# Two layers of cross-attention and a routed feed-forward: note cells reset early, staged tiles refilled at other steps, adds ahead of weight splits, and batch 0 of the attention operands kept in SBUF

## What was changed

- The sorted rows' note cells are reset at steps 4 to 6 of the feed-forward instead of 16 to 18, together with the copy into the spare rows of the output.
- The staging tiles are refilled at steps 19 to 24 instead of 20 to 26, in other groups; the notes are read back at steps 25 to 27 instead of 27 to 29, and the last expert's weights are loaded at steps 24 to 26, its first matrix in two halves, instead of at step 19.
- In the routed steps GpSimd issues the add of block k-3 before it splits the weights of block k, instead of after it. Only the last layer waits for its last add; layer 1 waits for layer 0's adds where it loads `x`. For that `y` and the adds' semaphores live in the whole program.
- In layer 0, `prep` writes `a` and `v` of batch 0 straight into the SBUF tiles that `attend` reads, with one more ScalarE copy for each head, one more VectorE copy for every second head, and a DMA from SBUF to SBUF for the others; their stores and their loads at the start of `attend` fall away.

The diff, cut to its core:

```diff
 # prep
+        STORED = range(0 if kept is None else 1, B)
+        A_STORES = 16 * len(STORED) * 2
...
-                    for b in range(B):
+                    if kept is not None:
+                        sp.dma_start(kept[1][S:P, (g * HG + heads.start) // 2], v_st[0:S, par, 0, heads.start + 1]
+                                     ).then_inc(s_vstored[par], 16)
+                    for b in STORED:
                         sp.dma_start(v_d[b, ...
...
+                    if kept is not None:
+                        h = g * HG + u
+                        act.activation(kept[0][:, :, h * S:(h + 1) * S], unit[:, :, 0], ACT.Copy)
+                    act.activation(a_st[:, par, :, STORED.start:, u * S:(u + 1) * S], unit[:, :, STORED.start:],
                                    ACT.Copy).then_inc(s_acopy, 1)
...
+                    if kept is not None and u % 2 == 0:
+                        dve.tensor_scalar(kept[1][0:S, (g * HG + u) // 2], unit_ps[0:S, 0, 0:D], maskcol[0:S, 0:1],
+                                          None, ALU.mult)
                     dve.tensor_tensor(v_st[:, par, :, u, :], unit_ps[:, 0, :].rearrange("p (a n) -> p a n", a=2),
...
 # attend
-            load_a(0)
-            if normed:
+                load_a(0)
                 sp.wait_ge(s_wqlo[1], 2)
-            load_v(0)
+                load_v(0)
+            if kept:
+                for i in range(PARTS):
+                    sp.sem_inc(s_araw[i], 16)
+                    sp.sem_inc(s_vraw[i], 16)
...
 # feed_forward
-STAGE_AT = {RANK_STEP + 3: (3, 4, 5), RANK_STEP + 4: (6,), RANK_STEP + 5: (7, 8), RANK_STEP + 6: (9, 10),
-            RANK_STEP + 7: (11, 12), RANK_STEP + 8: (13, 14), RANK_STEP + 9: (15,)}
-RESET_STEP, NOTE_STEP = NT, RANK_STEP + 10
+STAGE_AT = {RANK_STEP + 2: (3, 4), RANK_STEP + 3: (5, 6, 7), RANK_STEP + 4: (8, 9), RANK_STEP + 5: (10, 11, 12),
+            RANK_STEP + 6: (13, 14), RANK_STEP + 7: (15,)}
+RESET_STEP, NOTE_STEP = 4, RANK_STEP + 8
...
-                if n == RANK_STEP + 2:
-
+            def last_expert(n):
+                late = n - NOTE_STEP + 1
+                if late in (0, 1):
+                    half = slice(late * KC // 2, (late + 1) * KC // 2)
                     sp.wait_ge(s_blocks, 1)
-                    sp.dma_start(w_gu[:, SECOND_SLOT], gu[SECOND_SLOT]).then_inc(s_experts, 16)
+                    sp.dma_start(w_gu[:, SECOND_SLOT, half], gu[SECOND_SLOT][:, half]).then_inc(s_experts, 16)
+                if late == 2:
                     sp.wait_ge(s_dlo, 2 * FC)
                     load_down(SECOND_SLOT, s_experts, SECOND_SLOT)
...
             for k in range(MAX_BLOCKS):
-                gu_low(k + 2)
                 if k == 3:
...
                 if k >= 3:
                     add_rows(k - 3)
+                gu_low(k + 2)
             for k in range(MAX_BLOCKS - 3, MAX_BLOCKS):
                 add_rows(k)
-            pool.wait_ge(s_add, 16 * MAX_BLOCKS)
+            if last:
+                pool.wait_ge(s_add, 16 * MAX_BLOCKS)
...
 # program
                     def early(sp):
+                        if layer == 1:
+                            sp.wait_ge(s_add[0], 16 * MAX_BLOCKS)
                         for t in range(TB):
```

More of the change, by code:

```diff
@@ L99, in matmul3, with prep @@
     return pe.matmul(out, lo_w, hi_x, start=False, stop=stop)
-def prep(nc, tag, kv_heads, ctx_t, wk, wv, wq_t, wo, gq, gk, mask, a_d, v_d, early):
+def prep(nc, tag, kv_heads, ctx_t, wk, wv, wq_t, wo, gq, gk, mask, a_d, v_d, early, kept=None):
     normed = gq is not None
@@ L273, in _ @@
             for par in range(2):
-                act.sem_inc(s_astored[par], STORES)
+                act.sem_inc(s_astored[par], A_STORES)
             def squares(g):
@@ L292, in a_copies @@
                     act.wait_ge(s_aunit, HG * g + u + 1)
-                    act.activation(a_st[:, par, :, :, u * S:(u + 1) * S],
-                                   unit_ps[:, 1, :].rearrange("p (c b s) -> p c b s", c=KC, b=B),
+                    unit = unit_ps[:, 1, :].rearrange("p (c b s) -> p c b s", c=KC, b=B)
+                    if kept is not None:
+                        h = g * HG + u
+                        act.activation(kept[0][:, :, h * S:(h + 1) * S], unit[:, :, 0], ACT.Copy)
+                    act.activation(a_st[:, par, :, STORED.start:, u * S:(u + 1) * S], unit[:, :, STORED.start:],
                                    ACT.Copy).then_inc(s_acopy, 1)
@@ L307, in step @@
                     squares(g + 1)
-                act.wait_ge(s_astored[par], STORES * (i + 1))
+                act.wait_ge(s_astored[par], A_STORES * (i + 1))
                 a_copies(g, par, range(1))
@@ L321, in _ @@
             for par in range(2):
-                act.wait_ge(s_astored[par], STORES * (NG // 2 + 1))
+                act.wait_ge(s_astored[par], A_STORES * (NG // 2 + 1))
         @block.vector
@@ L425, in wq_staged, with attend @@
     return (a_raw, v_raw)[n // 2][:, n % 2 * KC * 512:(n % 2 + 1) * KC * 512].rearrange("p (c n) -> p c n", c=KC)
-def attend(nc, tag, x, s_x, a_raw, v_raw, s_wqraw, x_in, x_out, xn_out, a_d, v_d, mask, ident, s_ident,
-           zero_rows=None):
+def attend(nc, tag, x, s_x, a_raw, v_raw, s_wqraw, x_in, x_out, xn_out, a_d, v_d, mask, ident, s_ident, y2,
+           zero_rows=None, kept=False):
     normed = s_wqraw is not None
@@ L457, in attend @@
         p_lo = sb("p_lo", [P, NQ, P], F32R)
-        y = sb("y", [P, D])
+        y, xn2 = y2[:, 0], y2[:, 1]
         mv2 = sb("mv2", [P, 2])
         rstd2 = sb("rstd2", [P, 1])
-        xn2 = sb("xn2", [P, D])
         if normed:
@@ L592, in step @@
                 sp.wait_ge(s_y, t + 2)
-                sp.dma_start(x_out[bass.ds(t * P, P), :], y[:]).then_inc(s_store, 16)
+                sp.dma_start(x_out[bass.ds(t * P, P), :], y).then_inc(s_store, 16)
                 sp.wait_ge(s_xn2, t + 1)
-                sp.dma_start(xn_out[bass.ds(t * P, P), :], xn2[:]).then_inc(s_keep, 16)
+                sp.dma_start(xn_out[bass.ds(t * P, P), :], xn2).then_inc(s_keep, 16)
             tiles(sp, step, not normed)
@@ L841, in add_output @@
                 dve.wait_ge(s_store, 16 * (t + 1))
-                dve.tensor_tensor(y[:], x[:, j, :], o_ps[:], ALU.add).then_inc(s_y, 1)
+                dve.tensor_tensor(y, x[:, j, :], o_ps[:], ALU.add).then_inc(s_y, 1)
             def result_norm(t):
                 dve.wait_ge(s_y, t + 2)
-                moments(dve, s_ln2, 3 * t, y[:], stats[:], mv2[:], carrier[:])
+                moments(dve, s_ln2, 3 * t, y, stats[:], mv2[:], carrier[:])
                 dve.wait_ge(s_rstd2, t + 1)
                 dve.wait_ge(s_keep, 16 * (t + 1))
-                dve.tensor_scalar(xn2[:], y[:], mv2[:, 0:1], rstd2[:, 0:1], ALU.subtract, ALU.mult).then_inc(
+                dve.tensor_scalar(xn2, y, mv2[:, 0:1], rstd2[:, 0:1], ALU.subtract, ALU.mult).then_inc(
                     s_xn2, 1)
@@ L1041, in tile_at, with feed_forward @@
     return n % NT
-STAGE_AT = {RANK_STEP + 3: (3, 4, 5), RANK_STEP + 4: (6,), RANK_STEP + 5: (7, 8), RANK_STEP + 6: (9, 10),
-            RANK_STEP + 7: (11, 12), RANK_STEP + 8: (13, 14), RANK_STEP + 9: (15,)}
-RESET_STEP, NOTE_STEP = NT, RANK_STEP + 10
+STAGE_AT = {RANK_STEP + 2: (3, 4), RANK_STEP + 3: (5, 6, 7), RANK_STEP + 4: (8, 9), RANK_STEP + 5: (10, 11, 12),
+            RANK_STEP + 6: (13, 14), RANK_STEP + 7: (15,)}
+RESET_STEP, NOTE_STEP = 4, RANK_STEP + 8
 assert NOTE_BLOCKS * 3 == MAX_BLOCKS
-def feed_forward(nc, tag, x_in, x_mid, x_out, xn_d, gate_t, sorted_d, gu, dn, ident, s_ident):
+def feed_forward(nc, tag, x_in, x_mid, x_out, xn_d, gate_t, sorted_d, gu, dn, ident, s_ident, y, s_add, last):
     with ExitStack() as ctx:
@@ L1070, in feed_forward @@
         res = sb("res", [P, 2, D])
-        y = sb("y", [P, 2, D])
         xT = sb("xT", [P, 2, KC, P], F32R)
@@ L1141, in feed_forward @@
         s_spare = sem("spare")
-        s_add = sem("add")
         s_rawgu = [sem(f"rawgu{c}") for c in range(KC)]
@@ L1230, in weights_loaded @@
             elif v == 2 and what == 0:
-                eng.wait_ge(s_experts, 48 * E)
+                eng.wait_ge(s_experts, 48 * E + 16)
             elif v == 0:
@@ L1309, in step @@
                         s_notes, 16)
+                last_expert(n)
             load_rows(0)
@@ L1776, in program @@
         s_ident = sem("ident")
+        y = sb("y", [P, 2, D])
+        s_add = [sem(f"add{i}") for i in range(2)]
         for layer, x_in, x_att, x_mid, x_out in ((0, x, x1, x2, x3), (1, x3, x4, x5, out)):
@@ L1798, in program @@
                     prep(nc, f"p{layer}", 8 * (layer + 1), ins["ctx_t"], w("wk"), w("wv"), w("wq_t"), w("wo"), gq, gk,
-                         mask, a_d, v_d, early)
+                         mask, a_d, v_d, early,
+                         kept=None if layer else (a_raw[:].rearrange("p (c n) -> p c n", c=KC),
+                                                  v_raw[:].rearrange("p (q n) -> p q n", q=NQ)))
```

(6 more changed lines are left out.)

## The program it belongs to

```python
x = x + L0_xattn(layernorm(x), ctx, mask, Wq, Wk, Wv, Wo)
x = x + L0_ffn(layernorm(x), gate, gate_up, down, shared_gate_up, shared_down)
x = x + L1_xattn(layernorm(x), ctx, Wq, Wk, Wv, Wo, gq, gk)      # as L0, q and k with an RMS norm
x = x + L1_ffn(layernorm(x), gate_w, w1, w2, w3, sw1, sw2, sw3)

def xattn(x, ctx):
    q, k, v = x @ Wq, ctx @ Wk, ctx @ Wv                          # per head
    return softmax(q @ k.T * scale, masked) @ v @ Wo

def ffn(x):
    p = softmax(x @ gate.T); w, i = top_k(p, 2)
    y = sum over the 2 chosen experts e of w_e * (silu(x @ g_e.T) * (x @ u_e.T)) @ d_e.T
    return y + (silu(x @ sg.T) * (x @ su.T)) @ sd.T
...
```

## Where the time went without the edit

| | |
|---|---|
| median of 3 runs | 1937.68 us (1937.2 to 1940.07) |
| the profiled execution's own time / its span | 1941.79 us / 1940.1 us |
| TensorE (PE) busy | 1739.8 us, 90% of the span |
| VectorE (DVE), ScalarE (ACT), GpSimd (POOL) busy | 1152.2, 862.8, 789.2 us |
| mean granted TensorE clock | 0.955 of full speed |
| TensorE's waits, by the releaser: `m_xt_ps` for the DMA of `m_src` | 23.5 us in 4 waits, the longest 9.2 |
| `t_xt_ps` for DVE `t_xn` | 27.3 us in 3 waits, the longest 11.9 |
| `m_gu_ps` for POOL `m_gu_lo` | 6.7 us in 2 waits, the longest 3.3 |

### Its profile

The page is one execution under the profiler, slowest core; times in us unless marked ns, Lnnn a source line. Parts: engine busy times, 40 slices in busy tenths (PEclk is TensorE's granted clock), DMA queues, the critical chain, the costliest instruction groups (busy, mean ns, idle before and its releaser), DMA issues. The chain is left out here.

```text
span 1940.1 us, 27648 instructions
## 1 busy us (share of the span) xinstructions
PE 1739.8 (90%) x9014; PEld 1512.6 (78%) x9014; DVE 1152.2 (59%) x1761; ACT 862.8 (44%) x1393; POOL 789.2 (41%) x535
## 2 busy tenths in 40 slices
PE   7759999699989999966858999999869998999995
PEld 5547877599978999954637888888769997899995
DVE  2269996335428888843546555555433542888884
ACT  1233331223217999951233232323122322799994
POOL 0033432200245888840006353535220034688884
PEclk9979999799989999987989999999989999999998
DMA  8965541677873444438862313130067787244443
GB/s 273 298 216 172 190 166 66 211 269 251 253 261 68 80 77 80 85 44 287 245 191 89 121 38 124 37 115 27 22 224 265 249 260 253 66 77 81 84 78 44
DMA packets 196036, 292.76 MB, mean 151 GB/s; under 512 B 34978, under 2 KB 86818, under 8 KB 193570
## 3 DMA queue, kind: packets, MB, share of 16 engines
q1 hardware_dynamic: 125762, 200.81, 31.4%
q0 software_dynamic: 16480, 37.37, 10.6%
q10 hardware_dynamic: 53664, 52.97, 8.8%
HBM read 176.16 MB, written 115.45 MB: 150 GB/s over the span
## 5 line engine op out<-in xcount | busy, mean ns | idle before, releaser
L1701 POOL TENSOR_TENSOR m_gu_lo<-m_w_gu,m_gu_hi 128x704 fp32r<-128x704 f32 x164 | 286.9, 1750 | 345.2 <-ACT m_gu_hi L1432 344.8
L97 PE MATMUL m_gu_ps<-m_gu_hi,m_xT 128*128 128x352 f32 (+1 forms) x1136 | 382.4, 337 | 6.7 <-POOL m_gu_lo L1701 6.7
L98 PE MATMUL m_gu_ps<-m_gu_lo,m_xT 128*128 128x352 f32 (+1 forms) x1136 | 370.4, 326 | 0.0
L99 PE MATMUL m_gu_ps<-m_gu_hi,m_xT_lo 128*128 128x352 f32 (+1 forms) x1136 | 370.1, 326 | 0.0
L1432 ACT ACTIVATE m_gu_hi<-m_w_gu 128x704 fp32r (+1 forms) x328 | 259.0, 791 | 27.5 <-PE m_gu_ps L99 21.3
L1527 DVE TENSOR_TENSOR m_gu_lo<-m_w_gu,m_gu_hi 128x704 fp32r<-128x704 f32 x164 | 195.5, 1193 | 62.4 <-ACT m_gu_hi L1432 61.8
L97 PEld LDWEIGHTS m_gu_ps<-m_gu_hi,m_xT 128*128 128x128 f32 x1136 | 216.8, 191 | 13.0 <-issue 7.4
L98 PEld LDWEIGHTS m_gu_ps<-m_gu_lo,m_xT 128*128 128x128 f32 x1136 | 217.0, 191 | 5.5
L99 PEld LDWEIGHTS m_gu_ps<-m_gu_hi,m_xT_lo 128*128 128x128 f32 x1136 | 216.3, 190 | 0.0
L97 PE MATMUL m_y_ps<-m_d_hi,m_hT 128*128 128x512 f32 x426 | 168.9, 397 | 10.7 <-DVE m_hT_lo L1545 10.7
L98 PE MATMUL m_y_ps<-m_d_lo,m_hT 128*128 128x512 f32 x426 | 167.7, 394 | 0.0
(11 more groups left out here) (182 smaller groups left out, 3476.7 us busy)
## 6 DMA issues: line engine op xcount, KB each, us to landing
m_w_gu<-in_gu SPq DMA_DIRECT2D x18, 1408.0 KB, 7.6
m_src<-sorted_rows ACTq DMA_DIRECT2D x78, 256.0 KB, 3.5
v<-p_v_st SPq DMA_DIRECT2D x64, 256.0 KB, 4.2
a<-p_a_st ACTq DMA_DIRECT2D x64, 256.0 KB, 5.3
a_raw<-a SPq DMA_DIRECT2D x32, 512.0 KB, 6.3
v_raw<-v SPq DMA_DIRECT2D x32, 512.0 KB, 7.9
m_res<-x SPq DMA_DIRECT2D x64, 256.0 KB, 4.4
m_src<-xn ACTq DMA_DIRECT2D x60, 256.0 KB, 5.1
```

The source lines that it names most:

```text
L97: pe.matmul(out, hi_w, hi_x, start=start, stop=False)
L98: pe.matmul(out, hi_w, lo_x, start=False, stop=False)
L99: return pe.matmul(out, lo_w, hi_x, start=False, stop=stop)
L1701: pool.tensor_tensor(gu_lo[:, c, :, 0:F], raw_gu(e, c), gu_hi[:, c, :, 0:F].bitcast(F32), ALU.subtract).then_inc(s_gulo[0], 1)
```

## Forecast, written ahead of the run

The prediction took TensorE, busy 90% of the span, as the bound, with gains only in the gaps: 8 + 8 + 8 + 5 + 2 = 31 us, so 1906.7. It predicted 1907 us, between 1892 and 1923.

## On the chip

Change in run time: +2.6%.

The changed kernel took 1987.73 us (median of 4 runs, 1981.27 to 2004.04), the kernel before 1938.32 us beside it: a ratio of 1.0257, with a 95% interval of 1.0215 to 1.0299. It is some 50 us slower, where 31 us less were forecast.

A forecast was written before the change was run, and what follows sets the result against it.

The forecast's parts named there:

- In the long runs of feed-forward steps nothing can be gained from the other engines.: Long runs of feed-forward steps: no gain possible from engines other than TensorE; the change acts on the gaps between them.
- The routing: Where each layer's scatters end: earlier note reset and later last-expert load remove most of the stall, 8 us per layer.
- The boundary and the end: Layer boundary: last add some 3 us earlier and not waited for, 8 us; kernel end: last add earlier, about 5 us.
- Batch 0 kept on chip: Layer 0's first scores: saves a 4.09 us wait for the low part of `a`, less extra preparation copies, 2 us.
- The way to a slower kernel that was named: Steps 23 to 31: SyncE, waiting at a refill, issues loads late; both layers stall 15 us longer, 1950 us; slower 0.06.

## Afterwards

### Why the prediction was wrong

The main cause of the slower time is the order of add and weight split on GpSimd. (A weight split makes a weight's low part; in each routed step VectorE and GpSimd make two low gate and up tiles each, GpSimd also issues the add of a result, and VectorE makes the low part of the rows.) With that order alone put into the kernel before, it took 2014.78 us against 1943.88; with that order alone taken out of the changed kernel, it took 1920.04 us. The new order puts the add's issue, 1.55 us, behind ScalarE's result copy and ahead of GpSimd's first weight split. In about every second routed step (17 slow VectorE splits among 70 in one stretch of the changed kernel's trace, two splits to a step) GpSimd's two splits then follow each other without the gap of 0.65 us that they had, and VectorE's split, which can't run beside them, takes 3.80 us instead of 0.92. TensorE then waits for the rows' low part, which VectorE makes next, 55.9 us in all, and the stretches from first to last add grew from 250.2 and 250.1 us to 286.9 and 284.4. That it is GpSimd's reading, and not the adds or its lateness, is shown by a kernel in which GpSimd only writes zeros there (it leaves out those low parts): same order, same adds, VectorE's split at 0.89 us, 250.7 and 250.9 us from first to last add, 1907.8 us.

Point by point:

- **"In the long runs of feed-forward steps nothing can be gained from the other engines."** No run contradicts that, but the failed step lies right there: from TensorE's full busy time the sum also took it that nothing could be lost in them, and put the new order down as an earlier add and no more. The runs show 36.8 and 34.3 us lost from first to last add in its place. TensorE was busy 20.00 of 20 us, but with little to spare: in the trace before, VectorE's splits in these steps ended 0.75 to 0.85 us after a split of GpSimd's, nearly all of them, a sign that VectorE already waited for GpSimd.
- **The routing, 16 us.** The mechanism was right: from the start of the feed-forward to the first add the changed kernel with the old order of add and split put back took 11.9 us less in layer 0 and 8.4 us less in layer 1. In the changed kernel ScalarE's wait for the scatters fell from 24.0 to 9.3 us in the two layers together, and TensorE reached the transposes of the hidden rows (`m_ht_ps`) of the second routed step 5.9 and 7.8 us sooner, 13.7 us in all.
- **The boundary and the end, 8 and 5 us.** Both came true. Counted from the last add it doesn't show (3.1 and 0.3 us), as the adds themselves moved; but from TensorE's last matmul in layer 0 to the first load of layer 1 the changed kernel took 9.9 us instead of 18.2, and from its last matmul to the end 13.2 instead of 18.8. That is 8.3 and 5.6 us. The order of add and split has a part of 6 to 10 us in these 13.9: with the old order put back 8.0 us of gain are left (5.1 and 2.9), and with the new order alone it is 10.0 (4.2 and 5.8).
- **Batch 0 kept on chip, 2 us.** The feed-forward of layer 0 starts 3.3 us earlier, so the size was near, but by luck. The wait that was to be saved is still 3.40 us long, instead of 4.09, and it is still a wait for the low part of `a`, now without a load ahead of it. The preparation, which was to get longer by the extra copies, ended 4.2 us earlier (TensorE's last work in it at 89.3 instead of 93.5). In it TensorE waited 1.2 us for ScalarE's copies of `a` instead of 8.8, and 2.2 for VectorE's copies of `v`. That fits copies that wait for fewer stores, but it was not tried by itself. In the four other kernels tried that keep batch 0 the preparation ended 2.2 to 2.9 us earlier and the feed-forward started 0.5 to 2.7 us earlier; in the one that doesn't, 0.6 earlier and 0.3 later.
- **The way to a slower kernel that was named, 1950 us.** (Its own terms, 30 us lost and 13 or 15 gained, give 1953 to 1955.) SyncE standing at a scatter while residual loads wait behind it does occur, after the last scatter of layer 1, where TensorE is busy 16.72 of 20 us; it takes part of the routing's gain and is not the cause of the loss. The rival that happened wasn't among those named.

By the trace the forecast's gains thus came in almost whole: 13.7 + 8.3 + 5.6 + 3.3 = 30.9 us of 31, and what was missing from the sum is the loss in the routed steps. Two kernels that avoid the collision with the new order kept measured 1907.8 us (GpSimd only writes) and 1904.6 us (no add is issued, one run), but each leaves out work. The first also runs its first two routed steps 5.3 and 5.4 us faster than the kernel before, which the changed kernel does not (0.0 and 1.2). That a whole kernel without the collision would take the forecast 1907 us is thus not shown.

### What to carry to other kernels

When an instruction is moved on an engine that isn't the bottleneck, look in the timeline at what its neighbours then run beside, and not only at whether their results come in time. Here VectorE and GpSimd both read two tiles in SBUF, and a split of VectorE's that in nearly every step ended 0.75 to 0.85 us after one of GpSimd's was the sign of an exclusion, visible before the change was made. The gap of 0.65 us between GpSimd's instructions was then a resource: what filled it cost VectorE the length of the next one. A wait put in to part two of them can move the collision to the next pair, as it did here (1992.73 us with a wait between GpSimd's two splits), so all instructions of the step must be laid out together.

### What was not expected of the hardware

- VectorE's split doesn't get in between two GpSimd splits that follow each other without a gap, although its record began before that of the second: it ended 0.76 us after both, 3.80 us in all. Undisturbed it takes 0.89 us.
- A GpSimd write of zeros over the same 128x704 elements, which reads nothing, left VectorE's split at 0.89 us.
- The times of the changed kernel spread more than those of the kernel before: 1981.27 to 2004.04 us over 4 runs, against 1937.2 to 1940.07 over 4. Beside the experiments the kernel before spread more, too, from 1933.44 to 1948.34 us over 14 runs. That this comes from the collision falling on more or fewer steps in each run was not tried.
